# Thirty-two scan states in groups of 4, 7, 7, 7, 7 in place of 6, 7, 7, 6, 6

## The diff under test

Only the list of sizes. The first step of each token half has four states in place of six, the fourth and fifth have seven in place of six. All that is derived from the list (exponentials per unit, bytes per load, instructions of y_sum per step, order of the inverse exponentials) follows it; the total of states, bytes and units is the same, and so is the size of the buffers, set by the largest group.

```diff
-SIZES = [6, 7, 7, 6, 6]
+SIZES = [4, 7, 7, 7, 7]
 FIRST = [sum(SIZES[:i]) for i in range(len(SIZES))]
 NG = len(SIZES)
 GM = max(SIZES)
```

## What the kernel has to compute

```python
def step(state, inp):                      # 32 states for each of 128 channels, over 512 tokens
    x_t, dt_t, B_t, C_t = inp
    A_bar = jnp.exp(dt_t[:, :, None] * A[None])
    B_bar = dt_t[:, :, None] * B_t[:, None, :]
    state = jnp.clip(state * A_bar + B_bar * x_t[:, :, None], -10.0, 10.0)
    y = jnp.einsum('bn,bdn->bd', C_t, state)
    return (state, y)
...
y = jnp.swapaxes(ys, 0, 1) * jax.nn.silu(z)
out = y @ out_w.T + out_b + residual       # then layernorm
...
for e in range(E):                         # 16 experts, top 2 by gate, and a shared one of twice the width
    h = jax.nn.silu(xf @ W1[e] + b1[e]) * (xf @ W11[e] + b11[e])
    y = y + (h @ W2[e] + b2[e]) * gates[:, e, None]
```

## Baseline

| | us |
|---|---|
| median of 3 runs | 242.93 (242.58 to 243.04) |
| the profiled execution's own time | 245.28 |
| span of its slowest core (core 6) | 243.5 |
| VectorE busy | 194.4 (80%) |
| TensorE busy | 182.9 (75%) |
| ScalarE busy | 154.4 (63%) |
| GpSimd busy | 139.6 (57%) |

### One profiled run, no edit

One profiled execution on the slowest core, in us unless ns is written; L12 is line 12 of the kernel. 1 busy time (PEld: TensorE's weight loads), 2 busy tenths in 40 slices (PEclk: granted clock), 3 DMA queues, 4 the chain that ended last, 5 costly groups with the idle time before them and its releaser, 6 DMA issues.

```text
span 243.5 us, 3865 instructions; the slowest of 8 cores (238.1 to 243.5 us)
## 1 busy us (share of the span) xinstructions
PE 182.9 (75%) x1130; PEld 163.5 (67%) x1130; DVE 194.4 (80%) x371; ACT 154.4 (63%) x437; POOL 139.6 (57%) x154
## 2 busy tenths in 40 slices
PE   0785042553361699788999999999788699999993
PEld 0544042553251697677988788888687599999993
DVE  2468599999999998777999999999968357566665
ACT  2377899988786868465779786787609722423340
POOL 4200776889996933631977597969862014545500
PEclk9999659555578555979999999999999859999999
DMA  6308997699999999704243802620000000000000
GB/s 157 88 11 171 209 265 230 73 252 311 278 286 239 284 308 289 242 0 90 73 122 24 280 26 34 161 46 22 0 3 1 0 0 24 0 0 3 3 3 22
DMA packets 11205, 28.18 MB, mean 116 GB/s; under 512 B 3344, under 2 KB 5808, under 8 KB 11184
## 3 DMA queue, kind: packets, MB, share of 16 engines
q1 hardware_dynamic: 10576, 26.92, 41.8%
q10 hardware_dynamic: 608, 1.01, 1.8%
HBM read 27.52 MB, written 0.41 MB: 115 GB/s over the span
## 4 chain that ended last, share of the span: by engine, by line
PE 29%; POOL 20%; DVE 16%; issue 16%; DMA 11%; ACT 5%; SPq 0%; POOLq 0%; DVEq 0%; ACTq 0%
DMA Ct<-bc_rows 7%; POOL Ct L462 6%; POOL Bt L451 6%; DVE e L991 6%; PE y_sum L585 5%; PE e L642 3%; PE f L609 3%; PE y_sum L642 3%; PE f L604 3%; ACT W1H L831 3%; PE f L605 3%; POOL S L530 3%; PE f L615 2%; DMA GR<-gate_rows 2%; DMA X<-in_x 2%
## 5 line engine op out<-in xcount | busy, mean ns | idle before, releaser
L585 PE MATMUL y_sum<-Ct,y_order 128*128 128x128 f32 (+1 forms) x280 | 50.3, 343 | 39.4 <-DVE Ct L1001 39.4
L585 PEld LDWEIGHTS y_sum<-Ct,y_order 128*128 128x128 f32 x280 | 47.5, 252 | 43.2 <-DVE Ct L1001 30.5
L795 ACT ACTIVATE e<-CC,absA 128x128 f32<-128x128 f32 x217 | 65.6, 354 | 9.8 <-DVE Ct L1001 8.0
L991 DVE TENSOR_TENSOR_SCAN e<-DD,e 128x774 f32<-128x774 f32 (+1 forms) x34 | 63.6, 1870 | 0.3
L462 POOL TENSOR_TENSOR Ct<-Ct,IV 128x384 f32<-128x384 f32 (+1 forms) x40 | 42.1, 1054 | 17.8 <-ACT IV L809 16.3
L451 POOL TENSOR_TENSOR Bt<-Bt,U 128x384 f32<-128x384 f32 (+1 forms) x39 | 41.4, 1064 | 15.2 <-DMA Bt<-bc_rows 15.2
L615 PE MATMUL f<-h2T,WE 128*128 128x256 f32 x144 | 37.9, 386 | 0.0
L520 POOL TENSOR_TENSOR W1L<-WE,W1H 128x512 fp32r<-128x512 f32 x16 | 20.5, 1283 | 26.4 <-DVE HID L1091 19.8
L867 ACT ACTIVATE S<-f,WE 128x256 f32<-128x256 f32 x36 | 15.1, 470 | 29.4 <-PE f L609 29.4
L809 ACT ACTIVATE IV<-CC,negA 128x256 f32<-128x256 f32 x64 | 28.9, 496 | 0.5 <-ACT gT L849 0.5
L642 PE MATMUL y_sum<-WE,HID 128*128 128x128 f32 x208 | 27.9, 277 | 0.7 <-DVE HID L1086 0.5
(11 more groups left out here) (209 smaller groups left out, 304.3 us busy)
## 6 DMA issues: line engine op xcount, KB each, us to landing
WE<-in_wexp SPq DMA_DIRECT2D x18, 386.0 KB, 15.1
Bt<-bc_rows SPq DMA_DIRECT2D x6, 768.0 KB, 8.1
Ct<-bc_rows SPq DMA_DIRECT2D x6, 768.0 KB, 11.9
Bt<-bc_rows SPq DMA_DIRECT2D x4, 896.0 KB, 14.1
Ct<-bc_rows SPq DMA_DIRECT2D x4, 896.0 KB, 14.8
GR<-gate_rows SPq DMA_DIRECT2D x12, 128.0 KB, 3.5
GR<-gate_rows ACTq DMA_DIRECT2D x1, 512.0 KB, 4.7
cs<-in_consts SPq DMA_DIRECT2D x1, 336.0 KB, 3.9
```

Of the source, the lines that this page charges most:

```text
L585: last = mm(YSA[:, cols], y_order[:, :], Ct[step % CRING][:, j * TB + cols.start:j * TB + cols.stop], start=first and j == 0, stop=False, ...
L795: last = A(eb(i)[:, j * SEG + 1:(j + 1) * SEG].rearrange("p (t w) -> p t w", w=2), c, ACT.Exp, scale=absA[:, n0 + j:n0 + j + 1])
L991: own(V.tensor_tensor_scan(e, DD[i % 2][:, 0:n * SEG], e, 0.0, ALU.subtract, ALU.min))
```

## Measured

Change in run time: +1.8%.

| | before | after |
|---|---|---|
| median, us | 242.99 (242.58 to 244.23, 4 runs) | 247.96 (246.09 to 247.99, 4 runs) |
| ratio | | 1.0177, 95% interval 1.0117 to 1.0237 |
| profiled execution: its own time, span of its slowest core | 245.28, 243.5 | 247.95, 246.1 |
| VectorE busy | 194.4 | 193.4 |

What follows compares the result with a forecast made beforehand. VectorE was taken to set the pace from 26 us to 181 us. Terms -2.1 + 3.3 + 0.3 gave +1.5 us, taken as +1.3 us for small gaps: 244.2 us, range 242.2 to 245.6 us.

Steps and rivals of the forecast that it cites:

- The engine that sets the pace: VectorE from 26 us to 181 us, with few gaps; its state work is conserved, only waits and chains can change the end.
- what a state costs: VectorE's time per state in a unit beside an expert: 0.41 us on average, about the same in the first half.
- The start: First four units: eight states fewer save 3.3 us; Bt and Ct landing 1 to 2 us earlier removes about 1.3 us of waits.
- the sum: Whole kernel: -2.1 us at the experts' start, +3.3 us in the last eight units, +0.3 us last y_sum; +1.5 us, taken as +1.3.
- The y_sum chain: End of the first half, TensorE at the low clock: 42 records in place of 36 take 1.4 us more.
- the norm chain: Behind the first gated y: scan 0.5 us, exponentials 0.6 us and y_sum 0.3 us shorter; experts start 2.1 us early.
- A lead of 0.7 us: At the first gated y: VectorE 2.1 us early, less the 1.4 us longer y_sum chain, leaves it 0.7 us early.
- the last eight units: End of the second half: each unit has seven states for six, together 3.3 us later.
- the last y_sum: End of the second half: the final y_sum takes 0.3 us longer.
- The strongest case for a faster kernel: Second half's first four units pass on their whole 3.3 us, the start gives 1.3 us: 241.9 us; faster had chance 0.2.

## Looking back

### Why the prediction was right in its direction and wrong in its size

**Main cause.** VectorE sets the pace from the first unit to the second read of y_sum (y_sum is the sum over the states that TensorE makes for each half of the tokens), and the states moved between units cost it nearly the same in sum. So the kernel (247.96 us for 242.99 us, ratio 1.0177, 1.0117 to 1.0237) got slower by the time in which VectorE now waits. Waits above 0.25 us between the first scan and the second read of y_sum add up to 9.4 us in the median core before and 13.2 us after, and that read stands at 181.2 and 184.6 us; behind it both kernels take the same 57.9 us on the cores that keep the full clock. Of the new waiting 0.9 us stand in the first four units, 0.7 us in the sixth, 1.1 us before the first read of y_sum and 1.4 us in the norm chain behind it. Some 1.9 us of the delay come from the first half: with the new sizes in the first half alone the kernel took 246.48 us, 0.93% above before (0.55 to 1.32%), and the median core's span was 241.6 us for 239.7 us.

**The engine that sets the pace, and what a state costs: right.** A unit is 64 tokens of one group of states, four units make a step; units 0 to 19 are the first token half, 20 to 39 the second. The forecast took 0.41 us a state in a unit, 3.3 us for eight. The pair of units it was read from is 4.51 and 4.06 us, which would be 0.45 us; the size used was nearer. From unit 11 to unit 19, eight more states took VectorE 27.5 us in place of 24.5 us, while a wait of 0.34 us fell to 0.21 us: 3.1 us of work. From unit 31 to unit 39 it was 35.2 us for 32.4 us, with a wait of 0.44 us gone: 3.3 us.

**The start: the step that failed.** It was argued that the first four units give back 3.3 us of work and another 1.3 us of waits, since their B and C rows are a third smaller and should land 1 to 2 us earlier, 4.6 us in all. Unit 3 ended only 2.2 us earlier. The waits for the first rows did not fall by 1.3 us but grew from 2.8 to 3.7 us in the median core: the first unit is over sooner, and the rows come when they came. With 512 KB, GpSimd's first use of Bt stood 5.9 to 6.7 us behind the load's issue, in the medians of five kernels; with 768 KB it was 5.7 to 6.6 us in those of three. Loading six states and using four left it at 5.7 us and the time at 247.05 us, beside 246.86 us for the changed kernel. The Trainium skill, "DMA: Bandwidth & Descriptors", section "Anatomy of one DMA", gives a DMA of the GpSimd path a fixed part of about 2 us and a part of bytes over 436 GB/s. By that rule a third fewer bytes are worth, as an estimate, 0.6 us; these loads are SyncE's, and no run here shows that difference, in a spread of 4.2 to 7.9 us between cores. With the loads of later steps held back until the first C rows had landed, B still took 6.0 us; only C came sooner, 8.9 us for 10.3 us, so the queue behind explains part of C and nothing of B.

**A wait that the sum did not have.** In four short units ScalarE must make the exponentials of the units of seven that follow and their inverse ones. VectorE then waits 0.7 us in the sixth unit, which it did not before. With two more inverses made in the first unit the wait was 0.31 us. It costs 0.5 us up to unit 7. The stretch from unit 7 to unit 11 took 0.3 us more on every core, and ScalarE's lateness shows there too. The end of unit 7, the GpSimd product that then waits for ScalarE's inverse exponentials, and VectorE's wait for the B product at the end of GpSimd's run, core 0 before and after:

```profile
45.65 2.03 DVE L991 TENSOR_TENSOR_SCAN e<-DD,e 128x903 f32<-128x903 f32 x1
48.78 1.13 POOL L462 TENSOR_TENSOR Ct<-Ct,IV 128x448 f32<-128x448 f32 x1 [1.04 <-ACT IV L809]
59.38 0.63 DVE L985 TENSOR_TENSOR DD<-f,Bt 128x448 f32<-128x448 f32 x1 [0.44 <-POOL Bt L451]
```
```profile
42.69 2.03 DVE L991 TENSOR_TENSOR_SCAN e<-DD,e 128x903 f32<-128x903 f32 x1
46.16 1.13 POOL L462 TENSOR_TENSOR Ct<-Ct,IV 128x448 f32<-128x448 f32 x1 [1.04 <-ACT IV L809]
56.76 0.63 DVE L985 TENSOR_TENSOR DD<-f,Bt 128x448 f32<-128x448 f32 x1 [0.45 <-POOL Bt L451]
```

The product starts 1.1 us behind unit 7 before and 1.4 us after, in the medians of the eight cores, and from it to the start of the B product that unit 11 needs GpSimd works 9.4 us in both. With the loads of later steps held back, VectorE waited 1.9 us or more for the second step's rows on four cores; there ScalarE had caught up, the product started 1.0 us behind unit 7, and the stretch took 15.2 us, as in the kernel before (15.3 us), for 15.6 us. Two more inverses made in the first unit did not shorten it (15.6 us), so that this part lies with ScalarE is read from the traces and was not tested by itself. So the start and ScalarE together turn a forecast lead of 4.6 us into 1.3 us at unit 11; the eight added states of the fourth and fifth step take 3.0 us, and the first half ends 1.7 us late.

**The y_sum chain and the norm chain: right in kind, near in size.** The sum gave 1.4 us to the longer y_sum of the first half; less the 0.8 us of the two state-units that VectorE itself adds in that time, 0.6 us should show behind unit 19. From unit 19 to the read of y_sum it took 3.8 us on all eight cores before. After, it took 4.4 us on the four cores whose granted clock is 0.50, TensorE's lower level, from 88 to 92 us: the 0.6 us. On the other four the clock rises for a part of the chain (means of 0.63 to 0.93 in these 4 us), and it took 3.2 to 3.9 us. So the size was right for the low clock that the forecast assumed, and only 0.2 us came of it in the medians of the ends. On core 5, at 0.50 throughout, the 42 matmul records took 9.50 us, for 8.27 us that 36 took before:

```profile
83.03 9.50 PE L585 MATMUL y_sum<-Ct,y_order 128*128 128x128 f32 x42 [2.33 <-DVE Ct L1001]
```

The chain through the norms to the experts was to be 1.4 us shorter; from the first read of y_sum to unit 27 it took 35.4 us for 37.0 us, 1.6 us. VectorE's waits in it grew, as such a chain lets one expect, from 2.0 to 2.3 us for the logits and from 0.8 to 1.5 us for the gate's activation.

**Sum.** A lead of 0.7 us was forecast at the first read of y_sum and 1.9 us of delay was measured, 2.6 us apart: 2.4 us at the start and 0.9 us behind ScalarE, less 0.3 us of states and 0.4 us of y_sum. From there to the second read the kernel was to lose 2.2 us and lost 1.5 us: 1.6 us gained for 1.4 us in the norm chain, 2.8 us lost for 3.3 us in the last eight units, where a wait went away, and 0.3 us in the last y_sum as forecast. The strongest case for a faster kernel, that the four short units of the second half pass their gain on, did not hold in the trace: with the new sizes in the second half alone they saved 2.1 us and the eight longer ones took back more, 90.7 us between the reads for 89.3 us. The direction of the forecast rests on the states and the chains, which were right; that its range was missed rests on the start and on the wait that was left out.

**What stays open.** With the second half alone changed the time is 0.27% below before (0.02 to 0.52%), although its stretch between the two reads of y_sum is 1.4 us longer. A part of that shows in the profile and looks like chance, of which one profile is no proof: its first read stands 0.8 us earlier with nothing changed ahead of it, on three of its cores by a higher granted clock in the y_sum, so that the second read is only 0.7 us late. Nor do the halves add up: 0.93% more with the first changed and 0.27% less with the second, but 1.47% more with both. Behind the second read some cores get a granted clock of 0.5 for some microseconds and end 1.5 or 3.0 us later. The core that did in the profile after, by windows of 2 us with the clock in the column before the last two:

```profile
197.00:199.00 2.00, 2.00 (x11) 2.00 (x11) 0.74 (x7) 0.71 (x3) 0.69 (x1) 0.50 0.00 0
199.00:201.00 2.00, 2.00 (x11) 2.00 (x11) 0.88 (x2) 0.44 (x2) 0.00 (x0) 0.50 0.00 0
```

and core 4 of the same execution, which did not:

```profile
198.00:200.00 2.00, 2.00 (x19) 2.00 (x19) 1.19 (x8) 0.95 (x3) 0.69 (x1) 1.00 0.00 0
200.00:202.00 2.00, 2.00 (x20) 2.00 (x19) 1.75 (x9) 0.84 (x2) 0.00 (x0) 1.00 0.00 0
```

TensorE does 11 instructions in 2 us on the one and 19 on the other. Profiles with the old second half showed it on 6 cores of 16, those with the new one on 6 of 48. If the new second half makes it rarer, that would pay for its 1.4 us; eight profiles are too few to show it, and it is only argued. The measured 3.6 to 4.3 us are the time of the slowest of eight cores, of which such a core can be one; the median core is 2.6 to 3.4 us late at the second read of y_sum.

### What to carry to other kernels

Work moved between the stages of one saturated engine is paid back in full where it lands, so a smaller first stage is worth only the waits that it removes; ask first what ends the waits of the start. If that is the landing of a first load, measure whether the landing moves with the bytes before counting on it. And an engine that prepares the next, larger stage under a smaller one needs the time that the smaller one no longer has: count its work against the new, shorter stage.

### What the runs showed of the hardware

A VectorE scan and a GpSimd product that start together take longer than alone, one or the other. VectorE's scan of 256 columns took 0.69 us at 18.46 us of the kernel before, with GpSimd idle. The same form of scan on core 0 and on core 1 of the changed kernel, each with the GpSimd product that starts with it:

```profile
46.18 1.66 DVE L1006 TENSOR_TENSOR_SCAN C<-cs,DT 128x256 f32<-128x256 f32 x1
46.16 1.13 POOL L462 TENSOR_TENSOR Ct<-Ct,IV 128x448 f32<-128x448 f32 x1 [1.04 <-ACT IV L809]
```
```profile
48.35 0.68 DVE L1006 TENSOR_TENSOR_SCAN C<-cs,DT 128x256 f32<-128x256 f32 x1
48.34 1.62 POOL L462 TENSOR_TENSOR Ct<-Ct,IV 128x448 f32<-128x448 f32 x1 [1.04 <-ACT IV L809]
```

Five cores show the first case and three the second. In the second VectorE is ahead by 1 us and then waits 1.53 us for GpSimd in place of 0.44 us, so it gains nothing.

The first broadcast loads go slowly though the DMA engines show as busy, and then the same kind of load goes fast. Core 1 after, windows of 4 us; the last two columns are the DMA share and GB/s:

```profile
18.00:22.00 4.00, 0.85 (x7) 0.66 (x6) 3.79 (x11) 2.51 (x10) 0.00 (x0) 0.94 0.59 97
22.00:26.00 4.00, 0.00 (x0) 0.00 (x0) 1.13 (x2) 4.00 (x13) 1.08 (x2) 0.50 0.87 116
26.00:30.00 4.00, 0.00 (x0) 0.00 (x0) 2.96 (x7) 1.24 (x5) 2.92 (x5) 0.50 1.02 234
30.00:34.00 4.00, 2.04 (x8) 1.78 (x8) 3.75 (x9) 3.84 (x13) 2.37 (x4) 0.50 1.03 366
```

With nothing queued behind the first two loads they are still far from that, on core 6 of that kernel:

```profile
18.00:22.00 4.00, 0.29 (x3) 0.10 (x1) 3.79 (x11) 2.67 (x10) 0.00 (x0) 0.74 0.59 89
22.00:26.00 4.00, 0.00 (x0) 0.00 (x0) 1.44 (x4) 4.00 (x13) 1.59 (x3) 0.50 0.99 167
```

A share of 0.87 moved 116 GB/s, one of 0.99 moved 167 GB/s and one of 1.03 moved 366 GB/s. What makes the first ones slow, the rows just written that all partitions read, or eight cores that start together, was not tried.
